# A fused adaLN block on one core: modulation in two parts, two stacking queues, reordered start and reordered last norm

**Profile.** How to read it: one execution, slowest core, us unless ns; L and a number is a source line. 1 busy time by engine, 2 the same in 40 slices (tenths; PEclk the granted TensorE clock), 3 DMA queues, 4 the chain that set the end, 5 groups by cost and what they waited for, 6 DMA issues and landing times.

```text
span 276.3 us, 5810 instructions
## 1 busy us (share of the span) xinstructions
PE 234.9 (85%) x1834; PEld 169.5 (61%) x1834; DVE 186.2 (67%) x789; ACT 165.7 (60%) x325; POOL 184.6 (67%) x333
## 2 busy tenths in 40 slices
PE   0661986986999998999989968999959997999983
PEld 0531654664665866667757745767747875777751
DVE  1424859599958897978869698474724678575650
ACT  2420675755777587776785658575457466644651
POOL 3503988678998899978996689433653553566561
PEclk9995799799999999999999999999989999999997
DMA  6917300272000560003746100022321350270011
GB/s 176 356 36 201 90 1 0 57 199 55 0 2 1 127 182 2 2 0 79 179 130 185 51 7 1 2 76 90 112 73 51 103 152 2 105 224 19 2 38 38
DMA packets 16030, 22.15 MB, mean 80 GB/s; under 512 B 2880, under 2 KB 7104, under 8 KB 15872
## 3 DMA queue, kind: packets, MB, share of 16 engines
q1 hardware_dynamic: 16000, 21.78, 27.6%
HBM read 12.20 MB, written 1.18 MB: 48 GB/s over the span
## 4 chain that ended last, share of the span: by engine, by line
PE 61%; DVE 12%; POOL 9%; ACT 9%; issue 4%; DMA 2%; SPq 1%; POOLq 0%; ACTq 0%; DVEq 0%
PE bank L744 61%; DVE sc L584 7%; POOL sc L238 6%; ACT pr L317 2%; POOL act_lo L263 2%; DMA wmod_sb<-in_w_mod 2%; ACT h_t L272 1%; POOL rstd L218 1%; ACT act_hi L430 1%; DMA qk_st<-qk 1%; ACT L447 1%; ACT h_hi L272 1%; SPq L168 1%; DVE mx L584 1%; DVE xn L496 1%
## 5 line engine op out<-in xcount | busy, mean ns | idle before, releaser
L238 POOL TENSOR_SCALAR sc<-sc,mx 128x256 f32<-128x256 f32 x256 | 120.9, 497 | 32.7 <-DVE mx L584 32.7
L584 DVE CUSTOM_DVE_ANT_0 sc<-bank,decay 128x256 f32<-128x256 f32 x256 | 91.5, 419 | 19.2 <-PE bank L744 18.5
L317 ACT ACTIVATE pr<-bank 128x512 f32<-128x512 f32 x128 | 69.5, 595 | 33.2 <-PE bank L744 33.2
L263 POOL TENSOR_TENSOR act_lo<-act,act_hi 128x512 fp32r<-128x512 f32 x36 | 46.4, 1291 | 46.0 <-ACT act_hi L430 46.0
L744 PE MATMUL bank<-id_f,sc 128*128 128x128 f32 x512 | 70.9, 282 | 4.9 <-ACT pr L317 3.3
L744 PEld LDWEIGHTS bank<-id_f,sc 128*128 128x128 f32 x512 | 58.4, 144 | 18.5 <-POOL sc L238 8.3
L709 DVE TENSOR_TENSOR gate_u<-bank,cwb 128x512 f32<-128x512 f32 x32 | 22.0, 688 | 27.4 <-PE bank L744 26.7
L447 ACT ACTIVATE bank<-bank 128x512 f32<-128x512 f32 x32 | 18.6, 582 | 27.5 <-PE bank L744 27.3
L744 PE MATMUL bank<-pr,v_one 128*32 128x256 f32 x512 | 34.6, 388 | 0.0
L744 PE MATMUL bank<-qk_st 32*128 32x256 f32 x256 | 16.8, 337 | 16.7 <-DVE mx L584 11.3
L715 DVE TENSOR_TENSOR act<-gate_u,bank 128x512 f32<-128x512 f32 x36 | 24.7, 687 | 8.7 <-ACT gate_u L451 3.8
(11 more groups left out here) (93 smaller groups left out, 268.0 us busy)
## 6 DMA issues: line engine op xcount, KB each, us to landing
qk_st<-qk SPq DMA_DIRECT2D x64, 128.0 KB, 2.7
cwb<-cw_dram SPq DMA_DIRECT2D x64, 128.0 KB, 2.9
wgu_sb<-in_w_gu SPq DMA_DIRECT2D x1, 1152.0 KB, 7.1
out_dram<-x_all SPq DMA_DIRECT2D x4, 256.0 KB, 2.7
x_all<-in_x SPq DMA_DIRECT2D x1, 768.0 KB, 6.3
wd_sb<-in_w_d SPq DMA_DIRECT2D x1, 576.0 KB, 8.8
wmod_sb<-in_w_mod SPq DMA_DIRECT2D x1, 384.0 KB, 4.2
x_all<-in_x SPq DMA_DIRECT2D x1, 256.0 KB, 2.8
```

Source lines behind the costliest of these rows:

```text
L238: last = nc.gpsimd.tensor_scalar(sc[:, n % RING, t, :], sc[:, n % RING, t, :], -1.0, mx[:, n % RING, t:t + 1], ALU.mult, ALU.add)
L263: nc.gpsimd.tensor_tensor(act_lo[:, u % FR, :], act[:, u % FR, :], act_hi[:, u % FR, :].bitcast(F32), ALU.subtract).then_inc(s["alo_ok"], 1)
L317: nc.scalar.activation(pr[:, n % RING, :, :].rearrange("p a b -> p (a b)"), ps_t[n % 2][:], ACT.Exp, scale=-1.0).then_inc(s["exp_done"], 1)
L584: last = nc.vector.tensor_tensor_reduce(sc[:, n % RING, t, :], ps_s[n % SB][:, t * SEQ:t * SEQ + SEQ], decay[:, t, :], 1.0, NEG, ALU.mult, ...
```

**Timings so far.**

- time, 3 runs: 277.07, 277.91, 282.48; median 277.91 us
- profiled execution: 278.13 us, of which span 276.3 us
- busy: PE, DVE, ACT, POOL: 234.9 (85%), 186.2 (67%), 165.7 (60%), 184.6 (67%) us
- chain that ended last: PE 61%, DVE 12%, POOL 9%, ACT 9%, issue 4%, DMA 2%
- first scores of chunks 0, 1, 2; FFN: 23.54, 63.25, 99.56; 178.47 us
- mean granted clock of PE: 0.964 of full

**Computes.**

```
mod = silu(c) @ Wmod                      # 8 x 6 x 128: sa, ca, ga, sb, cb, gb
ga, gb = (2*(g >= 0) - 1) * max(|g|, 0.25)
h = layernorm(x) * (1 + ca) + sa
scores = (h Wq + bq)(h Wk + bk)^T / sqrt(8) * exp(-alpha * |i - j|)
x = x + ga * (softmax(scores) (h Wv + bv) Wo + bo)
h = layernorm(x) * (1 + cb) + sb
p = softmax(h Wr); the two largest of 16 are kept as weights
x = x + gb * (sum_e p_e * (silu(h Wg_e) * (h Wu_e)) Wd_e + (silu(h Sg) * (h Su)) Sd)
```

**Change tried.**

`wmod_sb` is loaded by two DMAs (two blocks for attention, four others) with semaphores of their own, and PE makes the blocks in two groups in two banks (`modt_mm`, `modb_mm`); the product for `bo` moves behind `project_v`. DVE copies the first two blocks and normalizes ahead of `nalpha` and the rest. ACT runs `h1(0)` ahead of the decay's Exp. POOL clears `v_one` ahead of `ln1(0)`, and `nmean` stands between `var_e` and `rstd`. Of the first stack, two slots are issued by SP and two by ACT, each as its inputs are there; `stack_slot` issues one. FFN weights are loaded behind the second stack. ACT's splits move one quad ahead of DVE's. The last chunk's norm has its root after unit 6 and its shift after unit 7, and the steps behind it move one to three units later.

```diff
@@ -41 +41 @@
 SLOT_BLOCKS = ((Q_HI, K_HI), (Q_HI, K_LO), (Q_LO, K_HI), (Q_LO, K_LO))
-SPLITS = ((), (), (0,), (1, 2), (3,), (4, 5), (6,), (7, 8))
+SPLITS = ((), (0,), (1,), (2, 3), (4,), (5, 6), (7, 8), ())
 W_Q, W_K, W_V, W_O = range(4)
...
 SA, CA1, SB_, CB1, GA, GB = range(6)
+GA_IN, SB_IN, CB_IN, GB_IN = range(2, 6)
@@ -149 +155 @@
             sp.dma_start(x_all[:, 0:TT, :], x_v[:, 0:TT, :]).then_inc(s["ld_x0"], 16)
-            for ap, dram in ((ct_sb[:], c_t), (wmod_sb[:], w_mod)):
+            for ap, dram in ((ct_sb[:], c_t), (wmod_sb[:, SA:CA1 + 1, :], w_mod[:, SA:CA1 + 1, :])):
                 sp.dma_start(ap, dram).then_inc(s["ld_mod"], 16)
+            sp.dma_start(wmod_sb[:, GA_IN:, :], w_mod[:, GA_IN:, :]).then_inc(s["ld_mod_b"], 16)
             for ap, dram in ((id_f[:], ident), (wa_sb[:], w_attn), (vec_sb[:], vecs)):
...
             sp.dma_start(x_all[:, TT:, :], x_v[:, TT:, :]).then_inc(s["ld_x"], 16)
-            for ap, dram in ((wr_sb[:], w_r), (wgu_sb[:], w_gu), (wd_sb[:], w_d)):
-                sp.dma_start(ap, dram).then_inc(s["ld_ffn"], 16)
+
+            def load_ffn():
+                for ap, dram in ((wr_sb[:], w_r), (wgu_sb[:], w_gu), (wd_sb[:], w_d)):
+                    sp.dma_start(ap, dram).then_inc(s["ld_ffn"], 16)
...
             def stack(c, g):
-                if g == 0 or c == 0:
+                if g == 0 and c:
                     sp.wait_ge(s["qk_lo_ok"], c * 2 + 2)
...
                     sp.wait_ge(s["s_done"], (c - 1) * STEPS + 8 * g + 8)
-                for slot, (bq, bk) in enumerate(SLOT_BLOCKS):
-                    sp.dma_start(qk_st[slot:P:SLOTS, :, g, :].bitcast(F32),
-                                 qk[32 * g:32 * g + 32, bq:bk + 1:bk - bq, :].bitcast(F32)).then_inc(s_st[g], 16)
+                for slot in range(SLOTS):
+                    stack_slot(sp, g, slot)
+
+            def stack_first():
+                sp.wait_ge(s["qk_hi_ok"], 2)
+                stack_slot(sp, 0, 0)
+                sp.wait_ge(s["qk_lo_ok"], 2)
+                stack_slot(sp, 0, 1)
@@ -182 +196 @@
-                    stack(c, g)
+                    if c == 0 and g == 0:
+                        stack_first()
+                    else:
+                        stack(c, g)
+                    if c == 0 and g == 1:
+                        load_ffn()
@@ -211 +230 @@
-            def rstd_of(c, mv_, var_, rstd_, ready, mid, done):
+            def rstd_of(c, mv_, var_, rstd_, nmean_, ready, mid, done, neg, shifted):
...
+                if c:
+                    pool.wait_ge(s[shifted], c)
+                nc.gpsimd.tensor_scalar(nmean_[:], mv_[:, :, 0], -1.0, None, ALU.mult).then_inc(s[neg], 1)
...
-            def shift_of(c, mv_, nmean_, rstd_, nmr_, ready, mid, done):
-                nc.gpsimd.tensor_scalar(nmean_[:], mv_[:, :, 0], -1.0, None, ALU.mult).then_inc(s[mid], 1)
+            def shift_of(c, nmean_, rstd_, nmr_, ready, mid, done):
...
-                rstd_of(c, mv, var_e, rstd, "mv_ok", "vare_ok", "rstd_ok")
-                shift_of(c, mv, nmean, rstd, nmr, "rstd_ok", "nmean_ok", "nmr_ok")
+                rstd_of(c, mv, var_e, rstd, nmean, "mv_ok", "vare_ok", "rstd_ok", "nmean_ok", "nmr_ok")
+                shift_of(c, nmean, rstd, nmr, "rstd_ok", "nmean_ok", "nmr_ok")
...
-                rstd_of(c, mv2, var_e2, rstd2, "mv2_ok", "vare2_ok", "rstd2_ok")
-                shift_of(c, mv2, nmean2, rstd2, nmr2, "rstd2_ok", "nmean2_ok", "nmr2_ok")
+                ln2_root(c)
+                ln2_shift(c)
+
+            def ln2_root(c):
+                rstd_of(c, mv2, var_e2, rstd2, nmean2, "mv2_ok", "vare2_ok", "rstd2_ok", "nmean2_ok", "nmr2_ok")
+
+            def ln2_shift(c):
+                shift_of(c, nmean2, rstd2, nmr2, "rstd2_ok", "nmean2_ok", "nmr2_ok")
@@ -248 +275 @@
             pool.wait_ge(s["pool_init"], 1)
-            ln1(0)
             nc.gpsimd.memset(v_one[:], 0.0).then_inc(s["pool_init"], 1)
...
                 nc.gpsimd.memset(cells[:, :, VD + HD:VD + HD + 1], 1.0).then_inc(s["vone_ok"], 1)
+            ln1(0)
             for i in range(NCHUNK):
@@ -263 +290 @@
                     if i == 0 and u == 6:
-                        ln2(NCHUNK - 1)
+                        ln2_root(NCHUNK - 1)
+                    if i == 0 and u == 7:
+                        ln2_shift(NCHUNK - 1)
@@ -407 +436 @@
             nc.scalar.activation(silu_c[:], ct_sb[:], ACT.Silu).then_inc(s["silu_ok"], 1)
+            act_e.wait_ge(s["modt_ok"], 2)
+            h1(0)
             act_e.wait_ge(s["ld_decay"], 32)
...
             nc.scalar.activation(decay[:], decay[:], ACT.Exp, scale=nalpha[:, 0:1]).then_inc(s["decay_raw"], 1)
-            act_e.wait_ge(s["modt_ok"], 2)
-            h1(0)
             qk_hi_of(0, 0, ps_m)
             qk_hi_of(0, 1, ps_t[0])
+            act_e.wait_ge(s["qk_hi_ok"], 2)
+            act_e.wait_ge(s["qk_lo_ok"], 1)
+            stack_slot(act_e, 0, 2)
+            act_e.wait_ge(s["qk_lo_ok"], 2)
+            stack_slot(act_e, 0, 3)
             act_e.wait_ge(s["vone_ok"], 2)
@@ -464 +498 @@
                             weights_take(c - 1)
-                        if u >= 7:
-                            xn_of(c, rstd2, nmr2, xn2, "nmr2_ok", "xn2_ok", ((0, 1), (2, 3))[u - 7])
                     if i == 1:
-                        if u in (1, 2):
-                            h2(c, (u - 1,))
-                        if u == 8:
+                        if u < 2:
+                            xn_of(c, rstd2, nmr2, xn2, "nmr2_ok", "xn2_ok", ((0, 1), (2, 3))[u])
+                        if u in (4, 5):
+                            h2(c, (u - 4,))
+                    if i == 2:
+                        if u == 1:
                             router_exp(c)
-                    if i == 2 and u == 2:
-                        weights_take(c)
+                        if u == 5:
+                            weights_take(c)
             upper(c, NU - 1)
@@ -650 +685 @@
-                    if i == 0:
-                        for k in SPLITS[q]:
+                    if i == 0 and q:
+                        for k in SPLITS[q - 1]:
...
+            dve.wait_ge(s["modt_mm"], 1)
+            nc.vector.tensor_copy(mod_t[:, SA, :], ps_s[0][:, 0:NB]).then_inc(s["modt_ok"], 1)
+            nc.vector.tensor_scalar(mod_t[:, CA1, :], ps_s[0][:, NB:2 * NB], 1.0, None, ALU.add).then_inc(s["modt_ok"], 1)
+            ln_apply0()
...
-            dve.wait_ge(s["modt_mm"], 1)
-            nc.vector.tensor_copy(mod_t[:, SA:SB_ + 1:SB_ - SA, :],
-                                  ps_s[0][:, 0:2 * NB].rearrange("p (m b) -> p m b", m=2)).then_inc(s["modt_ok"], 1)
-            nc.vector.tensor_scalar(mod_t[:, CA1:CB1 + 1:CB1 - CA1, :],
-                                    ps_s[0][:, 2 * NB:4 * NB].rearrange("p (m b) -> p m b", m=2),
-                                    1.0, None, ALU.add).then_inc(s["modt_ok"], 1)
-            ln_apply0()
+            dve.wait_ge(s["modb_mm"], 1)
+            nc.vector.tensor_copy(mod_t[:, SB_, :], ps_s[1][:, 0:NB]).then_inc(s["modb_ok"], 1)
+            nc.vector.tensor_scalar(mod_t[:, CB1, :], ps_s[1][:, NB:2 * NB], 1.0, None, ALU.add).then_inc(s["modb_ok"], 1)
...
-            nc.vector.tensor_copy(gate, ps_s[0][:, 4 * NB:6 * NB].rearrange("p (m b) -> p m b", m=2)).then_inc(s["gate_a"], 1)
+            nc.vector.tensor_copy(gate, ps_s[1][:, 2 * NB:4 * NB].rearrange("p (m b) -> p m b", m=2)).then_inc(s["gate_a"], 1)
@@ -684 +719 @@
-            nc.vector.tensor_tensor(bo2[:], ps_s[1][:, 0:1], vec_sb[:, B_O:B_O + 1], ALU.add).then_inc(s["bo_ok"], 1)
+            nc.vector.tensor_tensor(bo2[:], ps_s[2][:, 0:1], vec_sb[:, B_O:B_O + 1], ALU.add).then_inc(s["bo_ok"], 1)
@@ -727 +762 @@
                     if i == 1:
-                        if u == 3:
+                        if u == 6:
                             h2_lo_of(c)
-                        if u == 5:
+                        if u == 7:
                             route_a(c)
-                        if u == 6:
+                        if u == 8:
                             route_b(c)
-                    if i == 2 and u == 0:
+                    if i == 2 and u == 3:
                         route_c(c)
@@ -939 +974 @@
-            for k, m in enumerate((0, 3, 1, 4, 2, 5)):
+            for k, m in enumerate((SA, CA1)):
...
+            pe.wait_ge(s["ld_mod_b"], 16)
+            for k, m in enumerate((SB_IN, CB_IN, GA_IN, GB_IN)):
+                last = mm(ps_s[1][:, k * NB:k * NB + NB], wmod_sb[:, m, :], silu_c[:])
+            last.then_inc(s["modb_mm"], 1)
...
-            mm(ps_s[1][:, 0:1], wa_sb[:, W_O, :], vec_sb[:, B_V:B_V + 1]).then_inc(s["bo_mm"], 1)
...
+            mm(ps_s[2][:, 0:1], wa_sb[:, W_O, :], vec_sb[:, B_V:B_V + 1]).then_inc(s["bo_mm"], 1)
@@ -1012 +1051 @@
                     if i == 1:
-                        if u == 1:
+                        if u == 3:
                             pe.wait_ge(s["cwt_ok"], c)
                             ln2t(c)
```

(4 more changed lines are left out.)

6 lines of the change are left out of this document (5 added, 1 removed).

**Estimate beforehand.** PE was taken to carry the chain except at the start, in attention chunk 0 and in the first FFN chunks. Gains 2.7 + 1.9 + 4.0 + 3.8 = 12.4 from 278.1 gave 265.7 us, range 262.8 to 270.3.

**Effect.** Change in run time: -4.6%.

The changed kernel takes 264.83 us (median of 4 runs, 263.33 to 266.14), the kernel before 277.83 beside it: a ratio of 0.954, 95% interval 0.950 to 0.958. The forecast was 265.7. The profiled execution took 263.93 us, its span is 262.1, its mean granted clock 0.975.

A forecast was written before the change was run, and what follows sets the result against it.

The forecast's parts named there:

- first scores of chunk 1 near 54.6: Sign that the forecast is right: PE starts chunk 1's first attention scores near 54.6 us.
- First modulation blocks: Start: smaller first DMA there 1.5 us earlier (bounds 0, 1.8); PE makes two blocks, not six, 1.8 us less.
- The root: Start: the root on POOL ends last, at 6.5, so DVE normalizes at 6.6 instead of 9.3: 2.7 us gained.
- POOL's order and ACT's order: Start: var_e still begins near 4.98 behind the memsets; ACT's table load and Exp (2.00 us) cost nothing, 0.16 spare.
- R1: Rival at the start: a gap on POOL between the memsets and var_e; 4.0 us, chance 0.13.
- Two queues: First stack: fourth slot issued at 18.6, not 20.75 (old frame); 1.9 us gained, bounds 1.0 and 2.1.
- FFN weights later: FFN loads behind the second stack still land by about 29 for ACT's split 0: cost 0, or 0 to 2.
- R4: Rival, slower than before: FFN weights land late and PE's first chunk stands; 10 us late gives 275.7; chance 0.03.
- Splits: Attention chunk 0: 2.7 us less PE waiting for DVE plus 1.3 of half clock, together 4.0; bounds 0 and 5.
- Last norm: FFN start: 2.3 us of PE's 2.90 hole plus 1.5 of half clock, together 3.8 gained; bounds 2 and 4.2.
- R3: Rival in the FFN: low part late by another path, low clock stays; 268.7 us; chance 0.10.
- Router steps: FFN: router_exp's two table loads two units later; PE's hole moves without shrinking: 0, bounds 0.5 either way.

The follow-up runs named there:

- PE was kept busy: Changed kernel with PE repeating the query product four times into an unused bank while waiting for the first stack: 265.64 us, ratio 0.954.
- old FFN order: Changed kernel with the last chunk's norm undivided after unit 6 and all router steps at their old units: the FFN section took 97.56 us.

**Why the prediction was right, point by point.**

The mechanisms were right in the main, the sizes less so. That the total came so close is in part luck: the two queues brought 1.3 us less than forecast, the splits' waits 1.6 more, and of the gain between the two profiled executions 1.6 is a half clock that the one of the kernel before happened to have. The sign "first scores of chunk 1 near 54.6" was met with 54.38 in the same way: the start came 0.85 us late, and chunk 0 was 1.1 shorter than forecast.

**First modulation blocks: the size was off, and harmless.** I took 2.7 us for the 128 KB and PE at 4.9. The load took 3.46 and PE began at 5.61; in one piece it began at 5.92. In this list of loads the smaller DMA, issued at 1.77 as before, landed little sooner, at 5.23 and not 6.02: the gain of 0.3 to 0.8 us lies between the lower bound of 0 ("if it only shares the engines with what follows") and the 1.5 I took. It cost little: `rstd` ended at 6.50, as forecast, and the copies of the two blocks, now last, let `xn` begin at 6.79.

**The root: right, for one reason more than I gave.** `xn` began at 6.79 (forecast 6.6) and `h_t` 2.9 us earlier (forecast 2.7). The 0.2 lost at its start were made up by `xn` taking 1.10 and not 1.68. I had costed the memset only as work on POOL, at a margin of 0.1. That its old place would have blocked DVE for 3.3 us once `xn` came early (4.36 against 1.10) was in no step. The sum was right because the change removed this by itself. The four later blocks end at 8.31, and `xn` would have let its transposes begin at about 8.0 where they begin at 8.15: the tie of 0 to 0.3 held.

**POOL's order and ACT's order: right.** `var_e` follows the memsets by 0.20 of idle time. R1's chance of 0.13, and its 4.0 in the 273.7, stood on a delay of `var_e` that no run shows: it starts at 4.98 before, at 4.99 here and at 5.00 with the memsets behind the root. The table load ends at 11.67 and the Exp starts at 11.69, and the high part of the queries comes 2.17 us after `h_t` is done, against 2.16 before: the 2.00 are covered.

**Two queues: wrong in size.** Forecast 1.9 with a lower bound of 1.0; measured about 0.6, and 0.65 in the stack's time from before to after. The failed step is "the bytes are the same and the four transfers overlap more". Once issued by two queues, the four were limited by the DMA engines: 512 KB at some 185 GB/s take 2.8 us from the first byte on, so the last slot took 4.10 and not 2.65. The earlier trace rows had the hint, in that four slots issued in 2.1 us are 128 KB every 0.7 us, and in the windows of the kernel before the engines moved 176 to 205 GB/s from 20.5 to 23; I read the 2.65 as the price of a slot however closely the four are issued.

**FFN weights later: right that it costs nothing here**, with 0.8 us to spare; it even helps the stack by some 0.35, which I had not counted. The experiment with half the bytes first showed the wait as soon as the start was 1.8 us earlier. R4's mechanism is real, only its price is 1.6 us and not 10.

**Splits: right mechanism, too small.** Forecast 4.0 (2.7 for waits, 1.3 for the clock), bounds up to 5; measured 6.0 (4.3 and 1.6). The mis-sized term is "of which I take three quarters, 2.7". Of the 3.5 us in the list of waits about 3.0 went, not 2.7. And the list ended at 60, so it held neither the wait of 0.86 at the end of the chunk nor the 1.27 of chunk 1's first quad, of which 0.42 and 0.83 went. Together these are the 4.3; nothing beyond PE's waits for DVE is needed. For the clock I counted 2.6 us at half rate; the windows of the kernel before have 0.78, 0.50 and 0.86 in the three stretches of 2 us from 47 to 53, which is half clock for about 3.4 us and costs about 1.7. It is a property of that profiled execution, not of the change alone, since the same wait came without it once (1.78 us with the old splits, at full clock).

**Last norm: the total right, its division wrong.** Forecast 3.8, measured 3.8 to 4.1; PE's hole 0.51 (forecast 0.6), full clock. But the text gave the gain to POOL doing "the root alone". The experiment with root and shift together loses only 0.25. What counts is the sentence that I set second: ACT no longer stands in `xn_of`. R3 is excluded.

**Router steps: right.** Forecast 0. The two table loads stand at 216.29 and 217.86, and a wait of 1.6 us of PE for `act_lo` follows them, as the 1.64 before.

The errors of -0.85 (start), +2.0 (chunks 0 and 1) and +0.3 (FFN), with 0.3 in chunks that I had counted at nothing, add up to the 1.8 between 14.2 and 12.4.

**What varies.** Two places differ between executions whose code there is the same. Together they are as large as the spread of the changed kernel's runs, 263.3 to 266.1; that they cause it was only argued. In chunk 0 full clock comes back 7.5 us after the first scores in the changed kernel, and 10.4 us after them in the experiment with the FFN weights at the start, where chunk 0 took 35.42 us. In chunk 3, PE waits 1.71 us ahead of the score group at 150.92 (and of the same group in all twelve experiments, 2.03 us in the kernel before). In eight of the experiments the clock falls to 0.50 behind it; in the other four, the changed kernel and the kernel before it stays at 1.00. The same window, of the changed kernel and then of the one with the second stack held:
```profile
150.00:155.00 5.00, 4.00 (x48) 2.85 (x48) 4.76 (x30) 2.56 (x5) 4.75 (x12) 1.00 0.01 3
```
```profile
150.00:155.00 5.00, 3.29 (x32) 2.07 (x32) 4.97 (x31) 1.93 (x4) 4.33 (x10) 0.77 0.01 3
```
The section to the FFN is then 80.0 instead of 78.6 us; over all kernels here it was 78.6 to 78.9 where the clock stayed and 80.0 to 80.3 where it fell. No edit of the study touches that place.

**What to carry to other kernels.**

Take a change of a start apart by sections of the trace: edits that guard the same instruction (here a block, a memset and a small load) don't add up: undoing one alone lost 2.0 to 3.1 us of a gain of about 3. Before you issue a transfer earlier or from a second queue, divide its bytes by the rate that the windows show, and set that against the time from first issue to landing. Here 2.8 us (512 KB at some 185 GB/s) and about 1.5 us ahead of the first bytes left little of the 4.9 to 5.1 to the first scores: the second queue gained about 0.6, and sending half first gained 2.0 at the stack. When a step is moved forward, look at which cover behind it gets thin: here 1.8 us gained at the stack were lost at once to a load with 0.8 us to spare.

**What the runs showed of the hardware that I had not expected.**

With a POOL memset of 128 x 4128 values behind the root, beside DVE's `xn`, the memset held one DVE tensor_scalar of 128 x 128 for 3.79 us instead of 0.34, and was itself not slowed (3.54 us at both places).

The stack's time of the same code was 4.2 to 4.3 us on two chips and 4.9 to 5.0 on a third. The first stack's copies of `qk` to `qk_st`, in 128 KB slots, ran together at 180 to 217 GB/s with one queue (share of the DMA engines 0.69 to 0.84) and at 176 to 205 with two (0.91 to 1.09, the second stack held) once they moved, with about 1.5 us from the first issue to the first bytes, while the loads of the changed kernel reach 323 GB/s in the window from 4 to 6 us and 276 from 8 to 10.

After a wait of PE of 1.7 to 2.0 us in the attention half clock came in some executions and not in others: after 1.79 at 47 us before, but not after the same group's 1.78 with the old splits; after 1.71 in chunk 3 in eight experiments, but not in the four others or in the changed kernel, nor after 2.03 there before. The waits of 2.75 to 5.48 us ahead of the first scores, or in the first quad (3.04) where PE was kept busy, had it in all fourteen traces, and so did those of 2.90 (before) and 2.80 (old FFN order) in the FFN. Keeping PE busy ahead of the first scores left it 1.00 until 22 and 0.50 from 22.5 to 29: the half clock was moved and not removed.
